# State-space scan: stacked sources per level and level scores laid out by block transfers

## What was changed

A level uses 64 of the 128 source rows for each r. The new kernel stacks the 64 of r = 0 and the 64 of r = 1 on the 128 partitions, so that a level is one product in place of two. The stacking is done by transfers. At the end of the projection x is stored to DRAM (`x_kept`), and for each chunk and level the needed rows are loaded (`x_levels`). The scores of both r are copied to SBUF by ScalarE, stored to DRAM (`scores_kept`), and for each level the blocks that belong to it are copied from there, DRAM to DRAM, into a second scratch (`level_scores`) whose other places are zero; one load brings the seven stacked levels back. The blocks of level k are 2^k x 2^k numbers, 128 rows of 4 x 2^k bytes in all. The product with the level masks is gone, and so are the masks and their load. Only the diagonal keeps two products, with scores multiplied by the identity. The scores are computed three chunks ahead (`EARLY`). The source factors of the levels are stacked too: `decays` takes the sums with stacked columns and spreads `w` by seven more products. All transfers are issued by SyncE's queue in program order, and `w_out` is loaded after the transfers of chunks 0 and 1.

The diff, cut to its core. In `program`, `project` and `decays`:

```diff
-            p.gmask = p.sb(m, "level_mask", [P, LEV + 1, R, P])
+            p.x_kept = nc.dram_tensor("x_kept", (NT, R, P, DI), F32, kind="Internal").ap()
+            p.scores_kept = nc.dram_tensor("scores_kept", (NT, R, P + 1, P), F32, kind="Internal").ap()
+            p.level_scores = nc.dram_tensor("level_scores", (2, R, P // R * LEV + 1, P), F32, kind="Internal").ap()
...
+            nc.gpsimd.memset(zeros[:], 0.0).then_inc(p.sem("zeros_set"), 1)
+
+            def stacked(n, columns, level):
+                halves = columns.rearrange("p (a f i) -> p a f i", f=2, i=1 << level)[:, :, 0, :]
+                dst = p.stacked[:, n, :].rearrange("p (r a i) -> p r a i", r=R, i=1 << level)
+                return nc.gpsimd.tensor_copy(dst, halves.unsqueeze(1).to_broadcast([P, R, P >> (level + 1), 1 << level]))
+
+            g.wait_ge(p.sem("const_in"), 16)
+            g.wait_ge(p.sem("tri_in"), 16)
+            for l in range(LEV):
+                stacked(l, p.shift if l == 0 else p.tri[:, LEV + l - 1, :], l)
+                ins = stacked(LEV + l, p.ident, l)
+            ins.then_inc(p.sem("columns_stacked"), 1)
...
+            sp.wait_ge(p.sem("zeros_set"), 1)
+            for k in range(2):
+                sp.dma_start(p.level_scores[k, :, 0:P // R * LEV, :].rearrange("r (i l) t -> r i (l t)", l=LEV), zeros[:]).then_inc(p.sem("zeros_kept"), 16)
+            for c in range(NT):
+                p.after(sp, "proj_out", c)
+                sp.dma_start(p.x_kept[c].rearrange("r s d -> s r d"),
+                             p.xb[:, c, :].rearrange("p (r d) -> p r d", r=R)).then_inc(p.sem("x_kept"), 16)
+            sp.wait_ge(p.sem("zeros_kept"), 32)
...
-        sums += [(p.es[:, l + 1, :, :], p.shift if l == 0 else tri[:, LEV + l - 1, :]) for l in range(LEV + 1)]
+        sums += [(p.es[:, l + 1, :, :], p.stacked[:, l, :]) for l in range(LEV)]
+        sums += [(p.es[:, LEV + 1, :, :], tri[:, 2 * LEV - 1, :])]
         sums += [(p.cd[:], p.ones[:, 0:N])]
...
+                    if n == 2 * LEV:
+                        step(nc.vector.tensor_tensor(sums[n][0], sums[n][0], w, ALU.mult))
+                    else:
+                        v.wait_ge(S("w_spread"), n - LEV + 1)
+                        step(nc.vector.tensor_tensor(flat(sums[n][0]), flat(sums[n][0]), w_bank(n - LEV)[:], ALU.mult))
...
+            t.wait_ge(S("w_ready"), 1)
+            for k in range(LEV):
+                if k < 6:
+                    t.wait_ge(S("exp_out"), 2 * LEV + 2 + k - 5)
+                nc.tensor.matmul(w_bank(k)[:], p.stacked[:, LEV + k, :], flat(w), start=True, stop=True).then_inc(S("w_spread"), 1)
```

In `scan`, the transfers:

```diff
 BY_DVE = 5
-FIRST_BY_DVE = 7
+BY_POOL = LEV - BY_DVE
+EARLY = 3
...
+        def scale_levels(engine, k, lo, hi, e):
+            heads = lambda ap: ap.rearrange("p l (h q) -> p l h q", q=HD)
+            e = e.unsqueeze(3).to_broadcast([P, hi - lo, H, HD])
+            return engine.tensor_tensor(heads(xs[:, k, lo:hi, :]), heads(xk[:, k, lo:hi, :]), e, ALU.mult)
+
+        def stacked(rows, level):
+            return rows.rearrange("r s d -> (r s) d").rearrange("(a f i) d -> a f i d", f=2, i=1 << level)[:, 0, :, :]
+
...
+            def x_in(c):
+                if c >= 2:
+                    p.after(sp, "b_scaled_dve", c - 2)
+                    p.after(sp, "b_scaled_pool", c - 2)
+                for level in range(LEV):
+                    p.load(sp, f"b_x_in{c % 2}", xk[:, c % 2, level, :], stacked(p.x_kept[c], level))
+
+            def pairs_out(c):
+                p.after(sp, "b_pairs", c)
+                p.load(sp, f"b_pairs_kept{c % 2}", p.scores_kept[c, :, 0:P, :].rearrange("r s t -> s r t"), pairs[:, c % 2, :, :])
+
+            def blocks_moved(c):
+                sp.wait_ge(S(f"b_pairs_kept{c % 2}"), 16 * (c // 2 + 1))
+                if c >= 2:
+                    sp.wait_ge(S(f"b_scores_in{c % 2}"), 16 * (c // 2))
+                for level in range(LEV):
+                    n, width, count = 1 << level, P * LEV, P >> level
+                    from_pairs, to_levels = p.scores_kept[c], p.level_scores[c % 2]
+                    blocks = bass.AP(from_pairs.tensor, from_pairs.offset + n, [[2 * n * (P + 1), count], [P, n], [1, n]])
+                    places = bass.AP(to_levels.tensor, to_levels.offset + level * P + n, [[n * width + 2 * n, count], [width, n], [1, n]])
+                    sp.dma_start(places, blocks, allow_slow_non_contiguous=(n == 1)).then_inc(S(f"b_blocks_moved{c % 2}"), 16)
+
+            def scores_in(c):
+                sp.wait_ge(S(f"b_blocks_moved{c % 2}"), 16 * LEV * (c // 2 + 1))
+                if c >= 2:
+                    p.after(sp, "b_terms", c - 2)
+                p.load(sp, f"b_scores_in{c % 2}", gm[:, c % 2, :, :].rearrange("p l t -> p (l t)"),
+                       p.level_scores[c % 2, :, 0:P // R * LEV, :].rearrange("r (i l) t -> r i (l t)", l=LEV))
+
+            sp.wait_ge(S("x_kept"), 16 * NT)
+            x_in(0)
+            pairs_out(0)
+            blocks_moved(0)
+            scores_in(0)
+            x_in(1)
+            pairs_out(1)
+            blocks_moved(1)
+            scores_in(1)
...
+            for c in range(2, NT):
+                x_in(c)
+                pairs_out(c)
+                blocks_moved(c)
+                scores_in(c)
```

TensorE, VectorE and GpSimd in `scan`:

```diff
             def state_sum(c, k):
-                p.after(t, "b_scaled_dve", c)
+                p.after(t, "b_state", c)
+                p.after(t, "b_own", min(c + EARLY, NT) - 1)
+                p.after(t, "b_scaled_end", c)
                 for r in range(R):
                     ins = nc.tensor.matmul(p_st, p.bcr[:, c, r * N:(r + 1) * N],
-                                           xs[:, k, LEV + 1, r * DI:(r + 1) * DI], start=(r == 0), stop=(r == R - 1))
+                                           x_end[:, k, r * DI:(r + 1) * DI], start=(r == 0), stop=(r == R - 1))
                 ins.then_inc(S("b_state_summed"), 1)
 
...
             def terms(c, k):
-                p.after(t, "b_masked", c)
+                t.wait_ge(S(f"b_scores_in{k}"), 16 * (c // 2 + 1))
                 p.after(t, "b_scaled_dve", c)
                 p.after(t, "b_scaled_pool", c)
...
-                    parts = [(j, r) for j in ((0, 1) if l == 0 else (l + 1,)) for r in range(R)]
-                    for n, (j, r) in enumerate(parts):
-                        nc.tensor.matmul(p_terms[:, l, :], gm[:, k, j, r, :], xs[:, k, j, r * DI:(r + 1) * DI],
-                                         start=(n == 0), stop=(n == len(parts) - 1))
+                    if l == 0:
+                        for r in range(R):
+                            nc.tensor.matmul(p_terms[:, 0, :], own[:, c % (EARLY + 1), r, :], x_own[:, k, r * DI:(r + 1) * DI],
+                                             start=(r == 0), stop=False)
+                    nc.tensor.matmul(p_terms[:, l, :], gm[:, k, l, :], xs[:, k, l, :], start=(l > 0), stop=True)
                     if l == LEV // 2 and c >= 2:
                         y_multiply(c - 2)
...
-                nc.tensor.matmul(p_terms[:, LEV, :], bct[:, c % 3, R, :], state[:, k, :], start=True, stop=True).then_inc(S("b_terms"), 1)
-
-            turn(0)
-            turn(1)
-            scores(0)
+                nc.tensor.matmul(p_terms[:, LEV, :], bct[:, c % (EARLY + 2), R, :], state[:, k, :], start=True, stop=True).then_inc(S("b_terms"), 1)
+
+            for c in range(EARLY):
+                turn(c)
+                scores(c)
+            turn(EARLY)
             t.wait_ge(S("w_out_in"), 16)
             for c in range(NT):
                 k = c % 2
+                if c < NT - EARLY:
+                    scores(c + EARLY)
                 if c < NT - 1:
-                    scores(c + 1)
                     state_sum(c, k)
...
+            def own_scores(c):
+
+                p.after(v, "b_pairs", c)
+                if c > EARLY:
+                    p.after(v, "b_terms", c - EARLY - 1)
+                nc.vector.tensor_tensor(own[:, c % (EARLY + 1), :, :], pg.rearrange("p (r t) -> p r t", r=R),
+                                        p.ident.unsqueeze(1).to_broadcast([P, R, P]), ALU.mult).then_inc(S("b_own"), 1)
+
+            def scaled(c, k, e):
+                v.wait_ge(S(f"b_x_in{k}"), 16 * LEV * (c // 2 + 1))
                 p.after(v, "b_terms", c - 2)
-                nc.vector.tensor_tensor(gm[:, k, :, :, :].rearrange("p l r m -> p l (r m)"),
...
+            def sources(c, k):
 
                 p.after(g, "b_terms", c - 2)
-                for level in range(n):
-                    ins = scale(nc.gpsimd, c, k, level, p.es[:, level, c, :])
-                ins.then_inc(S("b_scaled_pool"), 1)
-
-            sources(0, 0, LEV + 2 - FIRST_BY_DVE)
+                scale(nc.gpsimd, x_end[:, k, :], c, p.es[:, LEV + 1, c, :]).then_inc(S("b_scaled_end"), 1)
+                scale(nc.gpsimd, x_own[:, k, :], c, p.es[:, 0, c, :])
+                g.wait_ge(S(f"b_x_in{k}"), 16 * LEV * (c // 2 + 1))
```

(116 more changed lines are left out.)

1 line of the change is left out of this document (removed).

## The program it belongs to

```python
# H=32 heads of 8, two sources r per row, state of 64, chunks of 128 rows
cum  = cumsum(log_dA within a chunk)
dmat[l, m, h] = exp(cum[l, h] - cum[m, h])  if m <= l else 0
s[l, m, r]    = C[l] . B[m, r]                                  # per chunk, 2 x 128 x 128
y_intra[l, h] = sum over m, r of s[l, m, r] * dmat[l, m, h] * x_in[m, h, r]
S = decay * S + (state added by the chunk)                       # from chunk to chunk
y = rms(( y_intra + C . S_before ) * silu(z)) @ W_out
```

## Where the time went without the edit

| what | value |
|---|---|
| time, median of 3 | 652.27 us |
| time of the profiled execution | 652.45 us |
| its span in the trace | 649.6 us |
| TensorE busy | 515.3 us, 79% |
| VectorE busy | 401.0 us, 62% |
| GpSimd busy | 269.8 us, 42% |
| ScalarE busy | 237.8 us, 37% |

### Its profile

One profiled execution on the slowest core, in us unless ns is written; L12 is line 12 of the kernel. 1 busy time (PEld: TensorE's weight loads), 2 busy tenths in 40 slices (PEclk: granted clock), 3 DMA queues, 4 the chain that ended last, 5 costly groups with the idle time before them and its releaser, 6 DMA issues. The chain is left out here.

```text
span 649.6 us, 8299 instructions
## 1 busy us (share of the span) xinstructions
PE 515.3 (79%) x2607; PEld 415.1 (64%) x2607; DVE 401.0 (62%) x961; ACT 237.8 (37%) x561; POOL 269.8 (42%) x273
## 2 busy tenths in 40 slices
PE   3966716999999999577899999949889976397750
PEld 2633315888888787455688888736679876297740
DVE  4539986989889998575443625076922335554537
ACT  2772600131221322235422343333047646144433
POOL 0005741678787777346233354031001001267743
PEclk9997857999999999868999999969969995599985
DMA  7000010000000000040000000060000010111222
GB/s 250 1 1 0 0 41 1 2 0 1 1 1 2 0 1 1 5 157 2 0 2 0 0 0 0 0 266 1 0 2 1 1 35 22 53 45 54 50 81 82
DMA packets 17430, 18.84 MB, mean 29 GB/s; under 512 B 4240, under 2 KB 14608, under 8 KB 17008
## 3 DMA queue, kind: packets, MB, share of 16 engines
q1 hardware_dynamic: 15920, 15.36, 7.2%
q0 software_dynamic: 1472, 3.02, 1.8%
HBM read 14.77 MB, written 3.60 MB: 28 GB/s over the span
## 5 line engine op out<-in xcount | busy, mean ns | idle before, releaser
L803 PE MATMUL terms_psum<-x_scaled,scores 128*128 128x256 f32 x512 | 115.9, 381 | 1.2 <-DVE terms L897 1.2
L803 PEld LDWEIGHTS terms_psum<-x_scaled,scores 128*128 128x128 f32 x512 | 95.6, 191 | 13.0 <-issue 1.4
L675 POOL TENSOR_TENSOR x_scaled<-x_heads,source_scale 128x512 f32<-128x512 f32 x62 | 66.9, 1109 | 9.0 <-PEq L138 9.0
L257 POOL TENSOR_TENSOR x_res<-x_res,layer_out 128x128 f32<-128x128 f32 x48 | 22.9, 506 | 108.4 <-ACT layer_out L250 108.1
L1053 PE MATMUL hidden_psum<-hidden_high,mlp_weights_high 128*128 128x512 f32 x128 | 51.9, 405 | 6.6 <-ACT gelu_out L1124 2.6
L1053 PE MATMUL hidden_psum<-hidden_low,mlp_weights_high 128*128 128x512 f32 x128 | 50.5, 395 | 0.0
L1053 PE MATMUL hidden_psum<-hidden_high,mlp_weights_low 128*128 128x512 f32 x128 | 50.4, 394 | 0.0
L870 DVE TENSOR_TENSOR terms<-terms_psum,target_scale 128x768 f32<-128x768 f32 (+1 forms) x32 | 34.7, 1085 | 19.0 <-PE terms_psum L808 19.0
L666 POOL TENSOR_TENSOR terms<-terms 128x768 f32<-128x768 f32 x15 | 27.2, 1816 | 45.4 <-DVE terms L870 45.4
L675 DVE TENSOR_TENSOR x_scaled<-x_heads,scale_psum 128x512 f32<-128x512 f32 x75 | 46.0, 679 | 0.0
L1850 ACT ACTIVATE expert_hidden<-slot_up_psum,slot_vecs 128x128 f32<-128x128 f32 x92 | 26.2, 368 | 45.1 <-PE slot_up_psum L1809 45.1
(11 more groups left out here) (297 smaller groups left out, 1201.9 us busy)
## 6 DMA issues: line engine op xcount, KB each, us to landing
expert_w<-in_ew1T SPq DMA_DIRECT2D x1, 2048.0 KB, 7.9
expert_w<-in_ew2T SPq DMA_DIRECT2D x1, 2048.0 KB, 13.2
x_res<-in_L_attn_x SPq DMA_DIRECT2D x4, 256.0 KB, 3.8
level_mask<-in_level_masks SPq DMA_DIRECT2D x1, 1024.0 KB, 10.3
mlp_late_weights<-in_h1T SPq DMA_DIRECT2D x1, 1024.0 KB, 5.5
mlp_late_weights<-in_h2T SPq DMA_DIRECT2D x1, 1024.0 KB, 8.9
rows<-payload SPq DMA_DIRECT2D x2, 512.0 KB, 3.2
layer_out<-routed SPq DMA_DIRECT2D x4, 256.0 KB, 3.7
```

The costliest lines, as they stand in the source:

```text
L257: self.nc.gpsimd.tensor_tensor(self.x[:, c, :], self.x[:, c, :], self.ao[:, c, :], ALU.add).then_inc(self.sem("x_added"), 1)
L675: return engine.tensor_tensor(heads(xs[:, k, level, :]), heads(p.xb[:, c, :]), e, ALU.mult)
L803: nc.tensor.matmul(p_terms[:, l, :], gm[:, k, j, r, :], xs[:, k, j, r * DI:(r + 1) * DI], start=(n == 0), stop=(n == len(parts) - 1))
```

## Forecast, written ahead of the run

TensorE was taken to bound the kernel before; afterwards a 12.4 us transfer chain per chunk. Last terms 38 us later, tail 3 us shorter, 6 us added for small blocks: +41 us, 693 us, range 665 to 735 us.

## Timing with the edit

Run time went up by 38.8%.

The changed kernel takes 903.98 us (median of 4, 900.49 to 906.16), the kernel before 651.57 us in the same comparison. The ratio is 1.388, 95% interval 1.381 to 1.395. The forecast was 693 us, at most 735 us: the direction was right, the size was off by a factor of six.

The account below looks back on a forecast made before the run.

Parts of the forecast that it names:

- forecast at 12.4 us: One chunk's transfer chain in the scan: 7.0 us issues, 3.4 waits, 0.5 loads of x, 1.5 small blocks and other traffic.
- TensorE bounds the kernel; without transfers a chunk would take 7 to 8 us: Scan: TensorE busy 75.00 of 75.00 us; computing alone would allow a chunk of about 7 to 8 us, against 10.1.
- Each chunk needs a chain of transfers that one queue issues in order, and no part of it overlaps the next chunk's: Scan, each chunk: 16 issues and two waits in one queue, 12.4 us, with nothing overlapping the next chunk's chain.
- a transfer of 128 KB landed 2.1 us after its issue, so each of the two waits adds at least 1.7 us: Waits for the score store and the block moves: at least 1.7 us each beyond the issue, 3.4 us a chunk.
- the loads of x cost no more than 3.6 us: Seven loads of x per chunk: 0.9 MB at 254 GB/s takes 3.6 us.
- the 1.5 us a round: Estimated addition to each chunk's transfer chain for small blocks and the other traffic: 1.5 us.
- the 6 us in all: Added to the whole kernel because blocks of 4 to 256 bytes may cost more than the 128 KB row tells.
- loads of x beyond their issues: Chunk's transfer chain: the loads of x take 3.6 us, 0.5 us more than their issues.
- 0.44 us an issue: Queue in the scan: one issue holds it 0.43 to 0.45 us, so a chunk's 16 issues cost 7.0 us.
- where 3 us had been put: End of the chain of sixteen rounds: the last landing was put at 3 us.
- 295 us for the start of chunk 15's terms: Last chunk: from near 91 us, sixteen 12.4 us rounds, 3 us loads between, 3 us last landing; 257.45 us before.
- The 3 us expected from a shorter tail: After the last chunk's terms start: the tail to the kernel's end shrinks by 3 us.

## Afterwards

### Why the prediction was right in direction and wrong in size

**Main cause.** The scan runs at the pace of a chain of transfers in one queue: 25.9 us a chunk, where the arithmetic alone needs 7.7 us. With the transfers of chunks 2 to 15 left out the kernel took 661.8 us in place of 904.0. That chain was forecast at 12.4 us, and the largest part of the miss is that three of a chunk's transfers ran on few of the sixteen DMA engines, because of the order of their dimensions. The load of the level scores (448 KB) has the source index r, of size 2, outermost; the load of x for level 6 has 2 outermost, that for level 5 has 4. In a round of the changed kernel the DMA rate stood at 46 GB/s, two engines' worth, for ten slices of 0.65 us. With the score load issued as two loads of 64 partitions, same bytes, the kernel took 790.5 us in place of 904.0; with levels 5 and 6 of x split alone 848.1 us; with both 758.5 us. So at least 145.5 of the 252.4 us lost are this one cause, for the splits also added five issues a round. The kernel with both splits still lies above the forecast's upper end of 735 us, so this was not the whole miss.

What the Trainium skill says of it, in "DMA: Bandwidth & Descriptors", section "Why a DMA increments its semaphore by 16 and not by 1": a transfer issued this way uses the largest number of engines, at most 16, that divides the size of the slowest dimension of both sides. The plateau of 46 GB/s for outermost dimensions of 2 and the three runs agree with it.

**"TensorE bounds the kernel; without transfers a chunk would take 7 to 8 us": right.** With the transfers of chunks 2 to 15 left out a chunk took 7.7 us, against 10.07 us before, and TensorE was busy for 80.27 of 85.00 us in the middle of the scan.

**"Each chunk needs a chain of transfers that one queue issues in order, and no part of it overlaps the next chunk's": right, and it decided the direction.** Scores computed three chunks ahead did not help: the queue never waited for scores, only for its own transfers, 93.2 us for the stores and 37.6 us for the moves. TensorE waited 150.3 us in all for score loads, and leaving the chain out after the second chunk gave 242 us back. Moving the x loads to ScalarE's queue, on top of both splits, took the kernel from 758.5 to 698.0 us.

**The step that failed: "a transfer of 128 KB landed 2.1 us after its issue, so each of the two waits adds at least 1.7 us", and the loads of x cost no more than 3.6 us.** The 2.1 us came from a load with 128 partitions outermost, the 254 GB/s from loads that kept the sixteen engines busy for 74% of their time, and both were used for transfers of any shape. The store of the pair scores did have the good shape, but it queued behind transfers that had not: it landed after 9.3 us in the median, and the seven loads of x took 9.04 us to issue. With the three loads split the store landed after 2.07 us. A lower bound was correct as a bound and then used as the value; the 1.5 us a round and the 6 us in all that were added for uncertainty were put down to small blocks in the main, the wrong suspect: with the block moves left out the kernel took 793.0 us, and a round lost only their issues and the wait for them.

| term of the round | forecast | changed kernel | with both splits |
|---|---|---|---|
| issues | 7.0 us for 16 | 17.4 us for 16 | 12.5 us for 21 |
| loads of x beyond their issues | 0.5 us | in the issues | in the issues |
| wait for the store | 1.7 us | 5.9 us | 1.5 us |
| wait for the moves | 1.7 us | 2.5 us | 2.4 us |
| small blocks and other traffic | 1.5 us | none seen | none seen |
| round | 12.4 us | 25.9 us | 16.6 us |

**The second mis-sized term: 0.44 us an issue.** That held for plain loads in the kernel before. The level loads of x took 4.12 / 7 = 0.59 us each with nothing queued, the block moves 4.44 / 7 = 0.63 us, and in the changed kernel the issues were also held up behind the score load (9.04 us for the same seven). Without any hold-up sixteen such issues are 0.50 + 4.12 + 0.47 + 4.46 = 9.6 us, not 7.0. This, and the five issues more, is why the round stayed at 16.6 us with both splits.

**The sum.** The chain began at 90.81 us, as foreseen. Sixteen rounds with the loads between them ended at 497.40 us, and the last score load gave TensorE its products at 508.89 us, 11.5 us later where 3 us had been put. The forecast was 295 us for the start of chunk 15's terms. Of the 214 us between them, (25.0 - 12.4) x 16 = 202 us are the rounds (25.0 us is their mean; the first, with nothing queued ahead, took 17.6), 8 us the last landing, 4 us the loads between. The 3 us expected from a shorter tail did not come: from chunk 15's terms to the end it is 394.3 us against 392.2 us.

**The late first product was no loss of its own.** TensorE stood 47 us for the output weights, which the queue loads after the transfers of chunks 0 and 1. But the end is set by chunk 15's score load, and that hangs on the queue alone, which waited for nothing but its transfers.

### What to carry to other kernels

Before a transfer is priced from another one's time, write down the outermost dimension of both its sides: a row is a price only for that shape, and one transfer on two engines delays everything behind it in its queue. Splitting such a load into pieces with the partitions outermost costs one issue each, here 0.6 us, and gave back 113 us for the score load. Where a chain of store, wait, copy, wait, load stands in one queue, the length of one round sets the pace, whatever is computed ahead; compare it with the compute time of the stage before taking a product away from an engine.

### What the runs showed of the hardware

- A queue's issue takes longer when its transfers back up: seven loads 4.12 us free, 9.04 us behind the 448 KB on two engines; a store 0.47 and 3.43 us. With that load in two halves the same issues took 4.25 and 0.47 us.
- Tiny packets were cheap for the engines: 9 ns for 4 or 8 B, 18 ns for 256 B, 46 ns for 1024 B, 140 ns for 3584 B. A move of 128 rows cost its issue of 0.63 us, not its packets; the last of seven landed 2.4 us after its issue ended.
- With TensorE idle between chunks its granted clock fell: 0.68 from 145 to 515 us, against 0.99 from 110 to 275 us before, with stretches at 0.50, the 1.2 GHz level, where a product's record is 634 ns and not 380. With the transfers of chunks 2 to 15 left out it was 1.00 from 165 to 250 us. That it cost little in the changed kernel follows from the transfers setting the pace; no run tested it alone.
- The Trainium skill says in "DMA: Bandwidth & Descriptors", section "Issuing engines are not separate DMA queues", that issuing from several engines saves only the issue time. The run with x on ScalarE's queue agrees, in that the round fell by 3.0 us (16.56 to 13.58) when 6.38 us of issues left SyncE's queue. The page calls that time usually small beside the transfer; here issues were 12.5 of the 16.56 us.
